# Attention values by one product of 128 rows, and a tower's weights issued after the small inputs

## The chip, the cores and the metric

The kernel runs on one core of a Trainium2 chip. The metric is the time of one execution on the device in microseconds; of several runs the median counts. Before the change the median of three runs is 4440.2 us (4437.23 to 4440.41).

The core's engines work side by side and meet at semaphores: PE (TensorE, matrix products; PEld is its loading of weights), DVE (VectorE), ACT (ScalarE), POOL (GpSimd) and SP (SyncE, which here only issues transfers). ACT and POOL issue transfers too. TensorE multiplies a stationary tile (the weights, rows by columns) by a moving tile that streams through; the result lands in PSUM, in banks of 512 floats per partition.

## The reference

2048 samples, each with 13 dense numbers and 26 table indices, give 39 rows of 64 numbers. A linear sum, a tower of three layers on the flat 2496 numbers, and three attention layers with a second tower behind them are added and go through a sigmoid.

```
def _interact(x, wq, wv, wr):
    b, f, e = x.shape                     # f = 39, e = 64
    d = e // H                            # H = 8
    q = jnp.einsum('bfe,oe->bfo', x, wq).reshape(b, f, H, d)
    v = jnp.einsum('bfe,oe->bfo', x, wv).reshape(b, f, H, d)
    scores = jnp.einsum('bihd,bjhd->bhij', q, q) / d ** 0.5
    attn = jax.nn.softmax(scores, axis=-1)
    out = jnp.einsum('bhij,bjhd->bihd', attn, v).reshape(b, f, e)
    return jax.nn.relu(out + jnp.einsum('bfe,oe->bfo', x, wr))

all_input = jnp.concatenate([dense_part, sparse_part], axis=1).reshape(b, -1)
linear_out = all_input @ lin_w.T + lin_b
dnn_out = _dnn(all_input, ...)            # 2496 -> 1024 -> 512 -> 256, relu
att = all_input.reshape(b, -1, E)
for i in range(ATT_LAYERS):               # 3
    att = _interact(att, att_wq[i], att_wv[i], att_wr[i])
att_out = _dnn(att.reshape(b, -1), ...)
return jax.nn.sigmoid(linear_out + dnn_out + att_out).squeeze()
```

## The kernel before

There are four stages, one behind the other: the first tower (`dnn_stage` with `pre` = "dnn", which also gathers the table rows, writes all rows to `x_rows` in DRAM and makes the linear sum), the attention, the second tower, and a short finish.

**The head of the first tower** (L459 to L523) is a block ahead of the loop over batches of 256 samples. SP issues five small loads, all counted on `small_in` (16 each, 80 when all have landed): the indices, the table's base rows, the dense numbers, the linear weights and `ident`. Behind them it issues the load of the dense embedding, which overwrites the indices' place and so waits for `idx_step` 2; then, after `zeros_ready`, four stores of zeros to the rows of `x_rows` past the last sample, whose source is `xT[:, HI]`; then `store_rows(0)`. ACT issues the tower's weights by `load_weights` (L206): eight tiles of 1280 KB, three biases, `w1`, `w2` and `w3`. Then it makes the high parts of the first two weight pieces (`high_piece`), waits for the stores of zeros, and makes the high parts of the turned rows (`high_rows`, into the same `xT[:, HI]`). DVE clears `xT[:, HI]` (L500), waits for `small_in` 80, makes row numbers in five steps, writes them to `rows_now`, multiplies the dense rows, writes `rows_next`, and makes the low parts (`low_piece`, `low_rows`). POOL issues 52 gathers of 128 rows for the first batch and, in `gather_next`, 13 for the second, one `DMA_INDIRECT` each; `gather_next` waits until the first half of the batch is turned and stored. PE turns the rows of each half once gathered. The loop starts when all engines have ended the block.

**The attention** works on units of 24 samples: 15 steps of 6 streams and 3 layers make 270 units. In a unit `x` holds 8 groups of 3 samples (117 = 3 * 39 columns), two halves of 4 groups one above the other in partitions 0 to 63 and 64 to 127. `pe_project` makes queries and residual, `pe_values` the values, `pe_turn` turns fresh rows of the first layer. Scores, shift and mixes run in banks of three (group, half of heads) pairs, 16 / 3 banks to a unit; the order on each engine is written out in Python, and three formulas (`project_at`, `turn_at`, `values_at`) say behind which bank's mixes a projection, a turn or the values of a unit stand on PE. Behind scores(b), PE does the shift of bank b - 2: it waits for POOL's diagonal (L1035), which waits for DVE's maxima (L988), which wait for the scores.

`pe_values` makes eight products with the stationary `x` of one group and one half (64 rows, 117 columns) and the moving weights `wv` (64 rows, 64 columns); the lower half goes to bank 0 of `psP`, the upper half to bank 1. `spread` (ACT) copies them three times, once for each sample of a group, into `v_sb`, scaled by a column that is one for that sample's rows and zero elsewhere. The mixes (L957) take `v_sb` of a group as stationary tile of 32 columns. `wv` holds the layer's weights twice, in partitions 0 to 63 and 64 to 127.

Of the kernel before, what the change touches and what calls it, by code (L numbers as in the profile page):

```python
# [29 lines left out]
F32 = mybir.dt.float32  # L30
# [6 lines left out]
P = 128  # L37
# [80 lines left out]
def dnn_stage(nc, sem, a, pre, rows_dram, first_row, total, ident, clear, lin_sum):  # L118
# [21 lines left out]
    with ExitStack() as ctx:  # L140
# [103 lines left out]
        def next_rows(n):  # L244
            nc.vector.tensor_copy(rows_next[:].unsqueeze(1), rows[:, bass.ds(n * Q, 1), 0:AHEAD]).then_inc(next_ready, 1)
# [214 lines left out]
        if gathers:  # L460
            with nc.Block() as block:
# [26 lines left out]

                @block.scalar
                def _(act):  # L490
                    load_weights(act)
                    for i in range(2):
                        high_piece(act, i)
                    act.wait_ge(zeros_stored, 16 * (-(-(rows_dram.shape[0] - B) // P)))
                    for pair in range(KH):
                        high_rows(act, pair)

                @block.vector
                def _(dve):
                    nc.vector.memset(xT[:, HI].bitcast(F32), 0.0).then_inc(zeros_ready, 1)  # L500
                    nc.vector.memset(ones[:], 1.0).then_inc(idx_step, 1)
                    dve.wait_ge(small_in, 80)
                    nc.vector.tensor_copy(idx_f, idx_in).then_inc(idx_step, 1)
# [12 lines left out]
                    dve.wait_ge(idx_step, 7)  # L516
                    dense_rows(dve, 0)
                    next_rows(1)
                    for i in range(2):
                        dve.wait_ge(w_hi, i + 1)  # L520
                        low_piece(i)
# [35 lines left out]
def attention_stage(nc, sem, a, x_dram, att_dram, ident, clear, F, K0, STEPS):  # L557
# [19 lines left out]
    with ExitStack() as ctx:  # L577
# [1 line left out]
        psum = lambda name, shape: ctx.enter_context(nc.psum_tensor(name, shape, F32))  # L579

        wqr = sb("wqr", [P, LAYERS, P])
        wv = sb("wv", [P, LAYERS, E])
        is_sample = sb("is_sample", [P, PACK])
        minus_diag = sb("minus_diag", [P, F])
        ones_raw = sb("ones_raw", [P, P])
# [114 lines left out]
        def pe_values(pe, ring, layer):  # L700

            for g in range(G4):
                for half in range(2):
                    rows = slice(64 * half, 64 * half + 64)
                    last = nc.tensor.matmul(psP[0:T, half, g * E:(g + 1) * E],  # L705
                                            x[ring][rows, g].rearrange("p s f -> p (s f)"),
                                            wv[rows, layer, :], start=True, stop=True)
                    if g == G4 - 1:
                        last.then_inc(v_done, 1)

        def act_take(act, ring):

# [8 lines left out]

        def spread(act, ring, k):

            dst = v_sb[:, ring].rearrange("p (b g) h c -> p b (g h) c", b=2)[:, :, :, k * D:(k + 1) * D]
            src = psP[0:T, :, 0:G4 * E].rearrange("p b (c d) -> p b c d", d=D)
            nc.scalar.activation(dst, src, ACT.Copy, scale=is_sample[0:T, k:k + 1]).then_inc(v_spread, 1)  # L726

        def blocks(t):
# [157 lines left out]
        with nc.Block() as block:  # L886
# [33 lines left out]
            def _(pe):  # L920
# [20 lines left out]
                for b in range(0, banks, 2):  # L941
# [8 lines left out]
                    for k in range(max(mixes_due(b), 0), max(mixes_due(b + 2), 0)):  # L950
                        u, g, hf = k // PARTS, k % PARTS // HALVES, k % HALVES
                        if k and k % PARTS == 0:

                            pe.wait_ge(o_copied, u)
                            pe.wait_ge(v_spread, PACK * u)
                        for q in range(QUADS):
                            last = nc.tensor.matmul(  # L957
                                psO[32 * q:32 * q + 32, hf, g * F:(g + 1) * F],
                                v_sb[:, u % V_RING, g, hf * QUADS + q, :],
                                e_sb[:, k // HALF % E_RING, k % HALF * QUADS + q, :], start=True, stop=True)  # L960
                        last.then_inc(mix_done, 1)
                    u = at(b, project_at)
# [161 lines left out]
def lay_out(inputs):  # L1124
# [24 lines left out]

    wq, wv, wr = (g[name].transpose(2, 0, 1) for name in ("att_wq", "att_wv", "att_wr"))  # L1150
    a["att_wqr"] = np.concatenate([np.concatenate([wq, wr], axis=2)] * 2).reshape(P, -1)
    a["att_wv"] = np.concatenate([wv, wv]).reshape(P, -1)
    a.update(constants(F))
    return {k: c(v) for k, v in a.items()}

# [14 lines left out]
```

## Time and profile before

| | us |
|---|---|
| median of three runs | 4440.2 |
| lowest and highest run | 4437.23, 4440.41 |
| the profiled execution, whole | 4465.75 |
| its span | 4463.6 |
| PE busy in it | 4074.8 (91%) |
| DVE busy | 2774.0 (62%) |
| POOL busy | 2338.1 (52%) |
| ACT busy | 2084.1 (47%) |

The profiled execution is one execution under the profiler; its span runs from the first to the last recorded instruction. Busy times are sums over the whole span, so they hide that the stages have different limits. In the trace's rows the first two numbers are start and length in us, then come engine, line, operation, the tiles written and read, how many instructions the row merges (x16), and in brackets the engine's idle time ahead of it and what ended it. An fp32 product is recorded as two matmuls and two weight loads.

### The profile page before, as it was taken

The page shows a single profiled execution, that of the slowest core. Times are in us where ns is not written, and L with a number is a line of the kernel's source. Part 1 is how long each engine was busy: PE and PEld are TensorE (multiplying, and loading weights), DVE is VectorE, ACT ScalarE, POOL GpSimd, SP SyncE. Part 2 cuts the span into 40 slices and gives each one's busy share as a digit, 9 for nine tenths or more (in the row PEclk, how much of TensorE's full clock was granted, in tenths as well). Part 3 has the DMA queues.
Part 4 walks back from the last instruction along what each step waited for, and adds up shares of the span by engine and source line. Part 5 has one row for each costly group of instructions (what it writes and reads, how often), then busy time and mean ns, then how long its engine had stood idle before and what let it go on. Part 6 is the DMA issues. An engine that isn't in the chain of part 4 may idle for free. (4 is left out here: it accounts for less than half of the span.)

```text
span 4463.6 us, 142161 instructions
## 1 busy us (share of the span) xinstructions
PE 4074.8 (91%) x60031; PEld 3487.5 (78%) x60031; DVE 2774.0 (62%) x3887; ACT 2084.1 (47%) x3553; POOL 2338.1 (52%) x2143
## 2 busy tenths in 40 slices
PE   0799998799999999999999999999999996999998
PEld 0788888677777777777777777777777776988998
DVE  1455554467777777777777777777777774333332
ACT  0333333255555555555555555555555553333332
POOL 4777776066656666566666656656566561000000
PEclk9999999899999999999999999999999998999999
DMA  5222222156666666667666676666666655001000
GB/s 194 52 49 56 45 58 44 40 126 140 152 145 147 154 144 149 148 146 153 141 152 145 147 154 139 154 139 151 150 144 153 140 141 196 23 23 46 23 23 1
DMA packets 928564, 505.22 MB, mean 113 GB/s; under 512 B 703860, under 2 KB 876868, under 8 KB 921460
## 3 DMA queue, kind: packets, MB, share of 16 engines
q1 hardware_dynamic: 910980, 470.03, 44.4%
q0 software_dynamic: 13728, 14.08, 2.3%
q10 hardware_dynamic: 3296, 13.12, 0.8%
q8 instruction: 415, 6.80, 0.6%
q14 instruction: 145, 1.19, 0.1%
HBM read 301.44 MB, written 195.53 MB: 111 GB/s over the span
## 5 line engine op out<-in xcount | busy, mean ns | idle before, releaser
L1035 POOL TENSOR_TENSOR m_diag<-m,minus_diag 117x468 fp32r<-117x468 f32 x1440 | 1531.2, 1068 | 1071.2 <-DVE m L988 1060.3
L929 PE MATMUL psS<-q_heads,q_bd 128*117 128x156 f32 x8640 | 1481.5, 306 | 24.3 <-PEq L91 14.9
L929 PEld LDWEIGHTS psS<-q_heads,q_bd 128*117 128x117 f32 x8640 | 1252.0, 181 | 260.7 <-issue 200.5
L988 DVE TENSOR_REDUCE m<-psS 117x12 f32<-117x468 f32 x1440 | 899.7, 630 | 569.9 <-PE psS L929 543.2
L1054 ACT ACTIVATE e_sb<-psS 117x468 f32<-117x468 f32 x1438 | 786.8, 563 | 594.0 <-PE psS L937 580.9
L937 PE MATMUL psS<-m_diag,ones_block 117*117 117x468 f32 x1438 | 695.7, 484 | 102.2 <-POOL m_diag L1035 93.1
L726 ACT ACTIVATE v_sb<-psP,is_sample 117x512 f32<-117x512 f32 x810 | 497.9, 685 | 242.0 <-PE psP L705 242.0
L225 POOL DMA_INDIRECT dnn_x<-in_table,dnn_rows_now x325 | 452.8, 1393 | 185.4 <-issue 96.6
L957 PEld LDWEIGHTS psO<-e_sb,v_sb 117*32 117x32 f32 x34432 | 408.1, 110 | 181.1 <-issue 176.0
L378 PE MATMUL dnn_ps<-dnn_xT,dnn_w_part 128*128 128x256 f32 (+1 forms) x3840 | 498.8, 291 | 54.2 <-PEq L91 54.2
L378 PEld LDWEIGHTS dnn_ps<-dnn_xT,dnn_w_part 128*128 128x128 f32 (+1 forms) x3840 | 481.4, 197 | 71.1 <-issue 55.0
L378 PE MATMUL att_ps<-att_xT,att_w_part 128*128 128x256 f32 (+1 forms) x3840 | 494.9, 290 | 24.8 <-PEq L91 24.8
L378 PEld LDWEIGHTS att_ps<-att_xT,att_w_part 128*128 128x128 f32 (+1 forms) x3840 | 477.3, 195 | 41.7 <-issue 25.6
L957 PE MATMUL psO<-e_sb,v_sb 117*32 117x39 f32 x34432 | 496.0, 206 | 1.9 <-issue 1.3
L750 DVE TENSOR_TENSOR mixed<-o_dense,qr 64x936 f32<-64x936 f32 x267 | 361.8, 1355 | 153.0 <-DMA o_dense<-o_rows 146.8
L718 ACT ACTIVATE qr<-psP 128x468 f32<-128x468 f32 x540 | 275.5, 563 | 382.0 <-PE psP L696 373.3
L336 DVE TENSOR_TENSOR att_w_part<-att_w_sb,att_w_part 128x1280 fp32r<-128x1280 f32 x128 | 191.0, 1493 | 361.6 <-ACT att_w_part L333 361.6
L937 PEld LDWEIGHTS psS<-m_diag,ones_block 117*117 117x117 f32 x1438 | 259.7, 181 | 149.2 <-POOL m_diag L1035 147.9
L333 ACT ACTIVATE dnn_w_part<-dnn_w_sb 128x1280 fp32r<-128x1280 f32 x128 | 163.0, 1274 | 382.6 <-PE dnn_ps L378 382.6
L333 ACT ACTIVATE att_w_part<-att_w_sb 128x1280 fp32r<-128x1280 f32 x128 | 162.9, 1274 | 367.6 <-PE att_ps L378 349.3
L705 PE MATMUL psP<-wv,x 64*117 64x64 f32 x4320 | 281.4, 270 | 22.7 <-ACT x L713 21.6
L696 PE MATMUL psP<-x,wqr 64*128 64x468 f32 x1080 | 287.7, 610 | 2.3 <-DMA minus_diag<-in_minus_diag 1.2
(68 smaller groups left out, 3213.7 us busy)
## 6 DMA issues: line engine op xcount, KB each, us to landing
q_heads<-q_rows SPq DMA_DIRECT2D x1080, 78.0 KB
o_rows<-o_back SPq DMA_DIRECT2D x267, 312.0 KB, 2.8
q_rows<-qr SPq DMA_DIRECT2D x540, 117.0 KB, 2.6
q_bd<-q_rows SPq DMA_DIRECT2D x810, 78.0 KB
o_dense<-o_rows SPq DMA_DIRECT2D x534, 117.0 KB
xt<-x_rows SPq DMA_DIRECT2D x180, 117.0 KB
att_rows<-x_out SPq DMA_DIRECT2D x174, 117.0 KB
x_rows<-dnn_x SPq DMA_DIRECT2D x16, 1248.0 KB, 4.6
```

The costliest lines, as they stand in the source:

```text
L225: nc.gpsimd.indirect_dma_start(out=x[:, q, (ND + n) * E:(ND + n + 1) * E], out_offset=None, in_=a["table"], in_offset=bass.IndirectOffsetO ...
L333: nc.scalar.activation(w_part[:, i % 2, HI], raw_piece(i), ACT.Copy).then_inc(w_hi, 1)
L378: last = nc.tensor.matmul(ps[:, t % 4, :], w_part[0:k, i % 2, wp, c - j * KH, :], xT[0:k, xp, c, :], start=(c == 0 and m == 0), stop=(c == ...
L696: nc.tensor.matmul(psP[:, half, 0:XN], wqr[rows, layer, :], x[ring][rows].rearrange("p g s f -> p (g s f)"), start=True, stop=True) \
L726: nc.scalar.activation(dst, src, ACT.Copy, scale=is_sample[0:T, k:k + 1]).then_inc(v_spread, 1)
L750: nc.vector.tensor_tensor(flat(mixed), o_dense[E:P].rearrange("p s x -> p (s x)"), flat(qr[s]), ALU.add) \
L929: last = nc.tensor.matmul(psS[0:T, b % RING, j * HC:(j + 1) * HC], q_bd[u % Q_RING][:, hf, g].rearrange("p s f -> p (s f)"), q_heads[u % Q ...
L937: nc.tensor.matmul(psS[0:T, b % RING, 0:HALF * HC], ones_block[0:T, 0:T], m_diag[:, b % RING].rearrange("p h f -> p (h f)"), start=False, ...
L957: last = nc.tensor.matmul(psO[32 * q:32 * q + 32, hf, g * F:(g + 1) * F], v_sb[:, u % V_RING, g, hf * QUADS + q, :], e_sb[:, k // HALF % E ...
L988: nc.vector.tensor_reduce(m[:, b % RING, :], psS[0:T, b % RING, 0:HALF * HC].rearrange("p (h f) -> p h f", h=HEADS), AX_X, ALU.max).then_i ...
L1035: nc.gpsimd.tensor_tensor(m_diag[:, b % RING], m[:, b % RING, :].unsqueeze(2).to_broadcast([T, HEADS, F]), minus_diag[0:T, :].unsqueeze(1) ...
L1054: nc.scalar.activation(e_sb[:, k % E_RING].rearrange("p h f -> p (h f)"), psS[0:T, k % RING, 0:HALF * HC], ACT.Exp, scale=SCALE) \
```

## The change

Two edits that have nothing to do with each other.

The values: `wv` becomes a tile of 128 by 128 per layer with the weights in the two diagonal blocks and zeros elsewhere. One product per group takes all 128 rows of `x` and gives both halves side by side, 128 columns, all in bank 0 of `psP`. `spread` then reads one bank, and `v_sb` keeps the groups in the order (group, half); the mixes look them up accordingly.

The head: ACT waits for `small_in` 80 before `load_weights`, and DVE's clearing of `xT[:, HI]` moves from the block's start to behind `next_rows(1)`.

```diff
                 @block.scalar
                 def _(act):
+                    act.wait_ge(small_in, 80)
                     load_weights(act)
...
                 @block.vector
                 def _(dve):
-                    nc.vector.memset(xT[:, HI].bitcast(F32), 0.0).then_inc(zeros_ready, 1)
                     nc.vector.memset(ones[:], 1.0).then_inc(idx_step, 1)
                     dve.wait_ge(small_in, 80)
...
                     dense_rows(dve, 0)
                     next_rows(1)
+                    nc.vector.memset(xT[:, HI].bitcast(F32), 0.0).then_inc(zeros_ready, 1)
                     for i in range(2):
                         dve.wait_ge(w_hi, i + 1)
                         low_piece(i)
...
-        wv = sb("wv", [P, LAYERS, E])
+        wv = sb("wv", [P, LAYERS, P])
...
             for g in range(G4):
-                for half in range(2):
-                    rows = slice(64 * half, 64 * half + 64)
-                    last = nc.tensor.matmul(psP[0:T, half, g * E:(g + 1) * E],
-                                            x[ring][rows, g].rearrange("p s f -> p (s f)"),
-                                            wv[rows, layer, :], start=True, stop=True)
-                    if g == G4 - 1:
-                        last.then_inc(v_done, 1)
+                last = nc.tensor.matmul(psP[0:T, A, g * P:(g + 1) * P], x[ring][:, g].rearrange("p s f -> p (s f)"),
+                                        wv[:, layer, :], start=True, stop=True)
+            last.then_inc(v_done, 2)
...
-            dst = v_sb[:, ring].rearrange("p (b g) h c -> p b (g h) c", b=2)[:, :, :, k * D:(k + 1) * D]
-            src = psP[0:T, :, 0:G4 * E].rearrange("p b (c d) -> p b c d", d=D)
+            dst = v_sb[:, ring].rearrange("p n h c -> p (n h) c")[:, :, k * D:(k + 1) * D]
+            src = psP[0:T, A, 0:GROUPS * E].rearrange("p (c d) -> p c d", d=D)
...
-                                v_sb[:, u % V_RING, g, hf * QUADS + q, :],
+                                v_sb[:, u % V_RING, g % G4 * 2 + g // G4, hf * QUADS + q, :],
...
-    a["att_wv"] = np.concatenate([wv, wv]).reshape(P, -1)
+    none = np.zeros_like(wv)
+    a["att_wv"] = np.concatenate([np.concatenate([wv, none], axis=2), np.concatenate([none, wv], axis=2)]).reshape(P, -1)
```

## Rows read from the trace of the kernel before

**Rows 1.** The page: span, and each engine's busy time, share and instructions.
```profile
span 4463.6 us, 142161 instructions
PE 4074.8 (91%) x60031; PEld 3487.5 (78%) x60031; DVE 2774.0 (62%) x3887; ACT 2084.1 (47%) x3553; POOL 2338.1 (52%) x2143
```
**Rows 2.** Busy times by stretch: bounds, length, engines, clock, DMA; head, then attention.
```profile
0.00:130.80 130.80, 9.02 (x40) 7.75 (x41) 18.79 (x26) 9.79 (x15) 62.78 (x69) 0.95 0.54 173
...
859.60:3722.00 2862.40, 2696.38 (x50270) 2194.16 (x50270) 2115.47 (x3051) 1578.38 (x2878) 1786.98 (x1710) 0.99 0.65 145
```
**Rows 3.** Timeline of 0 to 45 us, all engines: first issues, memset, first use of indices.
```profile
0.76 0.44 ACTq L210 DMA_DIRECT2D dnn_w_sb<-in_dnn_w  x1
0.76 0.45 SPq L464 DMA_DIRECT2D dnn_h<-in_sparse  x1
...
1.89 4.33 DVE L500 MEMSET dnn_xT<- 128x5120 f32 x1 [1.89 <-issue]
...
29.11 1.28 ACT L333 ACT_TABLE_LOAD   x1 [29.11 <-issue]
...
38.96 0.38 DVE L503 CAST dnn_h<-dnn_h 128x416 f32<-128x416 int32 x1 [32.74 <-DMA ident<-in_ident]
```
**Rows 4.** Transfers, 0 to 39 us: queue packets, MB, share; issues with us to landing.
```profile
q10 hardware_dynamic: 3296, 13.12, 86.4%
q1 hardware_dynamic: 4560, 0.41, 9.6%
...
dnn_h<-in_sparse SPq DMA_DIRECT2D x1, 208.0 KB, 29.5
...
ident<-in_ident SPq DMA_DIRECT2D x1, 64.0 KB, 4.7
```
**Rows 5.** Busy times by stretch, 10 to 15 us; last column GB/s.
```profile
10.00:15.00 5.00, 0.00 (x0) 0.00 (x0) 0.00 (x0) 0.00 (x0) 0.00 (x0) 1.00 1.01 418
```
**Rows 6.** Timeline, 42 to 131 us: gathers, DVE beside them, the loop's first products.
```profile
42.01 1.12 POOL L225 DMA_INDIRECT dnn_x<-in_table,dnn_rows_now  x1 [41.55 <-DVE dnn_rows_now L248]
...
43.52 1.96 DVE L252 TENSOR_TENSOR dnn_x<-dnn_h,dnn_dense_in 128x832 f32<-128x832 f32 x2 [1.79 <-DMA dnn_h<-in_embed]
...
49.48 0.95 POOL L225 DMA_INDIRECT dnn_x<-in_table,dnn_rows_now  x1 [0.31 <-issue]
...
123.16 0.94 POOL L225 DMA_INDIRECT dnn_x<-in_table,dnn_rows_next  x1 [0.30 <-issue]
...
130.80 62.11 PE L378 MATMUL dnn_ps<-dnn_xT,dnn_w_part 128*128 128x256 f32 x480 [16.95 <-PEq L91]
```
**Rows 7.** Transfers, 2000 to 2100 us: packets, MB and share of SP's queue.
```profile
q1 hardware_dynamic: 35454, 14.77, 69.9%
```
**Rows 8.** Timeline of PE, 2002 to 2007.5 us: turns, values, scores behind each.
```profile
2002.72 0.62 PE L688 MATMUL psP<-ident,xt 117*128 117x117 f32 x4
2003.18 0.97 PE L929 MATMUL psS<-q_heads,q_bd 128*117 128x156 f32 x6
...
2005.74 1.03 PE L705 MATMUL psP<-wv,x 64*117 64x64 f32 x16
2006.71 1.05 PE L929 MATMUL psS<-q_heads,q_bd 128*117 128x156 f32 x6
```
**Rows 9.** The page's groups: busy us, mean ns of one; the values.
```profile
L705 PE MATMUL psP<-wv,x 64*117 64x64 f32 x4320 | 281.4, 270 | 22.7 <-ACT x L713 21.6
```
**Rows 10.** Line 929, the scores: ns of one record, least, median, most.
```profile
L929 PE MATMUL psS<-q_heads,q_bd x8640: 292/297/612, 893.0 to 3713.4; 128*117 128x156 f32 x197
```
**Rows 11.** Line 378, the towers' weight products, by stretch: PE and PEld.
```profile
140.00:142.00 2.00, 2.00 (x18) 2.00 (x19) 1.00 0.16 34
140.00:143.00 3.00, 3.00 (x26) 3.00 (x27) 1.00 0.12 25
```
**Rows 12.** Waits of PE: us in total, times, longest.
```profile
PE psS L937 <- POOL m_diag L1035: 93.1, 111, 2.1
```
**Rows 13.** Timeline of PE, 1575 to 1582 us: a shift that waits.
```profile
1578.27 0.47 PE L937 MATMUL psS<-m_diag,ones_block 117*117 117x468 f32 x1 [0.73 <-POOL m_diag L1035]
```

## The prediction

> **What bounds the kernel now.** Read first the page's span and engine table, then the busy times by stage, then the two places that the change touches: the first 131 us engine by engine, and TensorE's order of work inside the attention stage. The page gives a span of 4463.6 us with TensorE busy for 91% of it [rows 1]. By stage [rows 2], TensorE is busy 9 us in the first 130.8 us and 2696 of the 2862 us of the attention stage. So there are two bounds. The head of the kernel is a chain without TensorE; the attention stage is TensorE's own order, where 270 units make their values in 4320 recorded matmuls, 16 a unit (each fp32 product is recorded twice) [rows 9].
>
> The chain of the head, step by step [rows 3]. SP starts issuing the five small inputs at 0.76 us, ACT the tower's weights at the same time. VectorE's first use of the indices is at 38.96 us, released by the landing of `ident`, the last of the five. The first gather follows at 42.01, 3.05 us later, and from there GpSimd issues one gather after the other until 124.10 (123.16 + 0.94); the loop's first product starts at 130.80 [rows 6]. All else in this stretch lies beside the gathers. So a microsecond taken from the landing of the small inputs is a microsecond of the span, as long as the gathers keep their pace.
>
> **Part 1, the weights behind the small inputs.** In the first 39 us the weights' queue held 86.4% of the DMA engines' time and the small inputs' queue 9.6%, for 4560 packets and 0.41 MB; the 208 KB of indices needed 29.5 us to land [rows 4], while 418 GB/s moved [rows 5]. With the weights held back, when does the fifth land? The trace does not show it alone, so two bounds. From below: five issues of 0.45 us [rows 3] begin the last at 0.76 + 4 x 0.47 = 2.6 us, and `ident` took 4.7 us under load [rows 4], so 7.4 us. From above: in an attention stretch the same queue moved 35454 packets in 100 us at 69.9% of the engines [rows 7], 507 per us at full share; 4560 of them take 9 us, and with 0.76 us ahead and half of `ident`'s 4.7 until packets move, 12 us; I allow 13. I take 10.5: 28.5 us earlier than 38.96, between 26 and 31.5.
>
> What that costs. ACT waits behind `small_in`, and all that ACT does in this block is queued behind: fourteen issues, the table load, two `high_piece`, then `high_rows`. Its issuing took from 0.76 to 29.11 us [rows 3], so it would end at 39, and later if the queue drains more slowly. The weights are 13.12 MB [rows 4], 31.4 us at 418 GB/s; the four stores of zeros, 400 rows of 2496 floats, 4.0 MB, add 9.6 us and the embedding 1. All has landed by 10.5 + 42 + 2 = 55 us, an estimate. ACT is free at about 50 and done with the two pieces at 54, where the gathers of the first half end at 49; the turning of that half is then some 5 us late. It is hidden: the second half's gathers go on until 80, and `gather_next` asks only for the first half's turns. If that cover were gone, the price would be those 5 us.
>
> The memset of 4.33 us [rows 3] moves from VectorE's wait, where it cost nothing, to behind `next_rows`, beside the gathers. Behind it stand `low_piece` and, through `zeros_ready`, SP's four stores, ahead of SP's stores of rows; the stores have 20 us until the first half is gathered. For the gathers there is a price: beside 4.84 us of VectorE's work (1.96 in the row at 43.52 and the 2.88 us that follow it) the first six gathers, 42.01 to 49.48, kept 1.49 us from start to start, and the 59 after them, to 123.16, kept 1.249 [rows 6]. That is 1.2 us lost for 4.84 us of work. For 4.33 more I charge 1.5, between 0 and 4.3 (it stops GpSimd wholly). Part 1 is worth 28.5 - 1.5 = 27 us, between 20 and 31.
>
> **Part 2, one product for both halves.** Before, 16 records a unit on two halves of 64 rows; after, 8 records of 128 rows and 128 columns. The values' first record starts at 2005.74 and the scores behind them at 2006.71: 0.97 us. Those six scores then take 1.05 us, the same six behind the turns, which also use all 128 rows, only 0.97 [rows 8]: behind a change of the array's shape the second product comes 0.08 us late, while its weights are loaded. The merged product moves this 0.08 from the scores to itself, since the mixes before it still use 32 columns; it does not go away. So the saving per unit is 0.97 - 8P, with P the spacing of the new records. No row shows P. Six scores of 156 columns take 0.97 us, the last lasting 0.297 [rows 8, 10]: (0.97 - 0.297)/5 = 0.1346 apart; for 128 columns 0.1104. That is the lower end. The towers' weight products, 128 weight columns and a moving tile that streams about as long as its weights load, stand further apart: 8 more records in one more microsecond, 0.125 [rows 11]. The merged product has 117 weight columns and is nearer to the scores, so I take 0.112: a saving of 0.97 - 0.896 = 0.074 us, 20 us over 270 units. The ends: 0.087 (23.5 us) and -0.03 (-8 us).
>
> Not all of it reaches the end. The attention stage's TensorE waits are for GpSimd's diagonal, 111 times, 93.1 us [rows 12]; where such a wait follows a values block and rests on work older than it, the saving turns into a longer wait. At most 111 of 270 units, at least none. In the stretches I followed, as at 1578.27 with 0.73 us [rows 13], the wait comes just ahead of the next values and rests on scores issued after the last ones, so it moves along. I keep 85%: 17 us.
>
> **What costs nothing.** `spread` reads the same 512 numbers, now from one bank; the order of `v_sb` is only an address for the mixes; `wv` grows from 96 to 192 KB in a load made once, ahead of four constants, with under a microsecond at stake.
>
> The sum against the profiled execution: 4465.75 - 27 - 17 = 4421.8 us, of which 4463.6 was the span. The median of the runs, 4440.2, lies 25.6 us below the profiled one; the same 44 us off it give 4396.
>
> **Rivals.**
> (a) *The merged records stand 0.12 to 0.13 us apart.* The values then give 0 to -19 us before the 85%; 0.121 is where they give nothing. For it: the towers' products with a weight load as long as the stream. Against: 156 columns at 0.135. Time 4413 to 4432, 4419 where 0.125 holds through.
> (b) *The weights slow the gathers.* The gathers that ran beside 4 MB of zeros kept 1.49 us and not 1.249. If that was the transfers' doing and not VectorE's, about 42 us of full queues cover 28 gathers and cost 6.7 us in place of 1.2, so 5.5 of the 27 are gone: 4402. Against: inside the loop gathers slow beside VectorE's work too, without heavy transfers. The Trainium skill (DMA: Bandwidth & Descriptors, Queues, rings and completion order) says that a DMA engine serves its queues in turn, packet by packet; by that rule the small inputs starved as the trace shows, 29.5 us for 208 KB, and the gathers' packets would now wait the same way behind the weights'.
> (c) *The small inputs are slow by themselves,* 4560 packets under 512 bytes; then ACT's wait only delays the weights and part 1 gives nothing: 4440 - 17 = 4423. Against: 9.6% of the engines' time.
> (d) *Slower: what a pair of halves streams sets the spacing.* The two halves run side by side, a pair every 0.97/8 = 0.121 us for 64 columns. If the columns set that, 128 columns take 0.242, and a unit costs 8 x 0.242 - 0.97 = 0.97 us more: +262 us, 4440 - 27 + 262 = 4675. It decides against the change from P = 0.134 on, where 270 x (8P - 0.97) passes 27 us. Against: the scores with 156 columns at 0.1346; a pair with 64 is thus set by something else, the load of its 117 weight columns. The Trainium skill (TensorEngine Tiling, Theoretical Speedup) promises up to twice the rate from two tiles of 64 rows; by that rule this change gives it away, and half of each new product multiplies zeros.
>
> **How the numbers follow.** Forecast (parts 1 and 2 as summed, (b) being within its range): 0.70, 4396, own range 4383 to 4410. (a) 0.17; (c) 0.06; (a) and (c) together, 4446 or so, 0.03; (d) 0.04. A measurement here can tell about 0.2% from no change, 9 us, so 4431 to 4449 counts as the same. Faster 0.90, same 0.06, slower 0.04. The low end 4380 is 31 + 23.5 us and a little over for waits that shrink along; the high end 4424 takes in (c) and most of (a).
>
> **What would show it.** In the profile after: VectorE's first cast near 10 us and the first gather near 13.5 (part 1; if the cast is early but the loop's first product is not 25 to 28 us earlier, (b)); ACT's first weight issue behind 10 us; 2160 records of values, eight starting 0.11 us apart; the scores behind them taking 0.97 us where they took 1.05; the attention stage some 17 us shorter; the time waited for GpSimd's diagonal not grown by more than a few us. The prediction is wrong if the six scores stay at 1.05, if eight records fill the 0.97 us again, or if the small inputs still land after 20 us.

## The result and the profile after

The changed kernel takes 4389.6 us, the median of four runs (4386.49 to 4394.08), beside 4440.3 us for the kernel before in four runs of the same session (4437.23 to 4443.49). The ratio is 0.9886, 95% interval 0.9869 to 0.9904: 50.8 us less. The forecast was 4396, 44 us less, and its range, 4380 to 4424, holds the time. The profiled execution took 4394.08 us.

The page of the changed kernel, span and engines, answers to [rows 1]. TensorE lost 34.6 us of busy time and 2160 instructions, and the span lost 71.7 us. The span overstates the gain: the profiled execution of before lay 25.4 us above its median, that of after 4.5 above its own, and 71.7 less 20.9 is the 50.8 of the timed runs. The profile of before was not taken beside these runs.

```profile
span 4391.9 us, 137841 instructions
PE 4040.2 (92%) x57871; PEld 3472.0 (79%) x57871; DVE 2766.3 (63%) x3887; ACT 2077.8 (47%) x3553; POOL 2329.0 (53%) x2143
```

The timeline of the first 20 us (start, length, engine, line, operation, tiles, count, idle time ahead and its releaser) answers to [rows 3]. The indices are used at 7.19 us and no longer at 38.96, and ACT's first weight issue stands at the same 7.19. The memset is now at 18.03, and the gathers beside it go on at their pace.

```profile
0.76 0.45 SPq L464 DMA_DIRECT2D dnn_h<-in_sparse  x1
1.26 1.38 SPq L465 DMA_DIRECT2D dnn_table_base<-in_table_base  x1
...
5.31 0.43 SPq L468 DMA_DIRECT2D ident<-in_ident  x1
7.19 0.41 ACTq L210 DMA_DIRECT2D dnn_w_sb<-in_dnn_w  x1
7.19 0.38 DVE L503 CAST dnn_h<-dnn_h 128x416 f32<-128x416 int32 x1 [6.31 <-DMA ident<-in_ident]
...
10.25 1.12 POOL L225 DMA_INDIRECT dnn_x<-in_table,dnn_rows_now  x1 [9.79 <-DVE dnn_rows_now L248]
...
17.13 0.94 POOL L225 DMA_INDIRECT dnn_x<-in_table,dnn_rows_now  x1 [0.30 <-issue]
18.03 4.33 DVE L519 MEMSET dnn_xT<- 128x5120 f32 x1 [1.00 <-issue]
18.38 0.95 POOL L225 DMA_INDIRECT dnn_x<-in_table,dnn_rows_now  x1 [0.30 <-issue]
19.63 0.94 POOL L225 DMA_INDIRECT dnn_x<-in_table,dnn_rows_now  x1 [0.30 <-issue]
```

The transfers of the first 12 us (issue, KB, us to landing) answer to [rows 4]: the 208 KB of indices landed in 3.3 us where they took 29.5, `ident` in 1.9 where it took 4.7. Below them stand the busy times of 20 to 45 us (last columns: clock, DMA share, GB/s): the weights moved at 417 GB/s beside 21 gathers.

```profile
dnn_h<-in_sparse SPq DMA_DIRECT2D x1, 208.0 KB, 3.3
...
ident<-in_ident SPq DMA_DIRECT2D x1, 64.0 KB, 1.9
```
```profile
20.00:45.00 25.00, 0.00 (x0) 0.00 (x0) 2.36 (x1) 0.00 (x0) 18.90 (x21) 1.00 1.01 417
```

The timeline again, 45 to 100 us, answers to [rows 6]: ACT issues until 48.80 and is late with `high_rows` (52.46), which nobody waits for; the last gather starts at 91.62, the loop's first product at 99.27, where it stood at 130.80.

```profile
48.83 1.28 ACT L333 ACT_TABLE_LOAD   x1 [48.83 <-issue]
...
49.76 2.82 PE L298 MATMUL dnn_psT<-ident,dnn_x 128*128 128x128 f32 x12 [49.76 <-DMA dnn_x<-in_table,dnn_rows_now]
...
52.08 1.66 POOL L225 DMA_INDIRECT dnn_x<-in_table,dnn_rows_now  x1 [0.30 <-issue]
52.46 1.55 ACT L314 ACTIVATE dnn_xT<-dnn_psT 128x512 fp32r<-128x512 f32 x3
...
91.62 0.94 POOL L225 DMA_INDIRECT dnn_x<-in_table,dnn_rows_next  x1 [0.30 <-issue]
...
99.27 0.98 PE L378 MATMUL dnn_ps<-dnn_xT,dnn_w_part 128*128 128x256 f32 x3 [16.91 <-PEq L91]
```

For the values, the page's group answers to [rows 9] and a stretch of TensorE's timeline to [rows 8]. There are 2160 records, 307.6 us of busy time where 4320 had 281.4; records overlap, so what counts is the distance between starts. From the values' first start (2038.65) to that of the scores behind them (2039.61) is 0.96 us, before 0.97; but the six scores behind them now take 0.97 us, before 1.05. So the block of values itself got no shorter; all that was gained shows in the scores behind it.

```profile
L704 PE MATMUL psP<-wv,x 128*117 128x128 f32 x2160 | 307.6, 286 | 22.7 <-ACT x L710 21.6
```
```profile
2037.97 0.47 PE L934 MATMUL psS<-m_diag,ones_block 117*117 117x468 f32 x1 [0.73 <-POOL m_diag L1032]
2038.37 0.35 PE L954 MATMUL psO<-e_sb,v_sb 117*32 117x39 f32 x16
2038.65 1.13 PE L704 MATMUL psP<-wv,x 128*117 128x128 f32 x8
2039.61 0.97 PE L926 MATMUL psS<-q_heads,q_bd 128*117 128x156 f32 x6
```

The waits (total us, times, longest) answer to [rows 12]: TensorE's wait for GpSimd's diagonal is 91.9 us, before 93.1. The other two, TensorE's for `q_heads` and SP's for the landing of `o_rows`, return in the experiments.

```profile
PE psS L934 <- POOL m_diag L1032: 91.9, 118, 2.3
...
PE psS L926 <- DMA q_heads<-q_rows: 8.6, 12, 2.4
```
```profile
SPq L904 <- DMA o_rows<-o_back: 125.8, 128, 3.0
```

### The profile page after: what moved, and what is told of

Same layout as the page of the kernel before. It is cut to its first block and busy times, and to the rows that moved or that the text cites. A ratio compares the mean times of both kernels' runs of the same rounds, so it can differ in the third digit from the quotient of the medians.

```text
span 4391.9 us, 137841 instructions
## 1 busy us (share of the span) xinstructions
PE 4040.2 (92%) x57871; PEld 3472.0 (79%) x57871; DVE 2766.3 (63%) x3887; ACT 2077.8 (47%) x3553; POOL 2329.0 (53%) x2143
## 5 line engine op out<-in xcount | busy, mean ns | idle before, releaser
L926 PE MATMUL psS<-q_heads,q_bd 128*117 128x156 f32 x8640 | 1443.5, 302 | 23.1 <-PEq L91 14.5
L934 PE MATMUL psS<-m_diag,ones_block 117*117 117x468 f32 x1438 | 691.5, 481 | 100.9 <-POOL m_diag L1032 91.9
L378 PE MATMUL dnn_ps<-dnn_xT,dnn_w_part 128*128 128x256 f32 (+1 forms) x3840 | 500.7, 292 | 52.5 <-PEq L91 52.5
L704 PE MATMUL psP<-wv,x 128*117 128x128 f32 x2160 | 307.6, 286 | 22.7 <-ACT x L710 21.6
L336 DVE TENSOR_TENSOR dnn_w_part<-dnn_w_sb,dnn_w_part 128x1280 fp32r<-128x1280 f32 x128 | 190.9, 1492 | 173.4 <-ACT dnn_w_part L333 173.4
```

The lines of the kernel that those rows point to most:

```text
L336: nc.vector.tensor_tensor(w_part[:, i % 2, LO], raw_piece(i), w_part[:, i % 2, HI].bitcast(F32), ALU.subtract).then_inc(w_ready, 1)
L378: last = nc.tensor.matmul(ps[:, t % 4, :], w_part[0:k, i % 2, wp, c - j * KH, :], xT[0:k, xp, c, :], start=(c == 0 and m == 0), stop=(c == ...
L926: last = nc.tensor.matmul(psS[0:T, b % RING, j * HC:(j + 1) * HC], q_bd[u % Q_RING][:, hf, g].rearrange("p s f -> p (s f)"), q_heads[u % Q ...
L934: nc.tensor.matmul(psS[0:T, b % RING, 0:HALF * HC], ones_block[0:T, 0:T], m_diag[:, b % RING].rearrange("p h f -> p (h f)"), start=False, ...
```

## The experiments

They ran in four sessions on different chips, and the kernel before took 4480.1, 4476.2, 4475.3 and 4417.6 us in them. So ratios are compared, each with the kernel before of its own session.

| kernel | session | median us | ratio | interval |
|---|---|---|---|---|
| head_only | 1 | 4444.5 | 0.9917 | 0.9903 to 0.9930 |
| wait_only | 1 | 4445.7 | 0.9916 | 0.9901 to 0.9931 |
| clear_only | 1 | 4483.7 | 1.0008 | 0.9999 to 1.0018 |
| values_only | 1 | 4462.5 | 0.9954 | 0.9941 to 0.9968 |
| values_five | 2 | 4462.4 | 0.9971 | 0.9959 to 0.9982 |
| values_64 | 2 | 4421.6 | 0.9877 | 0.9860 to 0.9893 |
| after_again | 3 | 4433.1 | 0.9898 | 0.9882 to 0.9915 |
| store_late | 3 | 4552.8 | 1.0172 | 1.0155 to 1.0189 |
| store_late_halves | 3 | 4578.5 | 1.0223 | 1.0199 to 1.0247 |
| act_moves | 4 | 4407.9 | 0.9976 | 0.9965 to 0.9988 |
| act_moves_halves | 4 | 4430.5 | 1.0027 | 1.0014 to 1.0039 |

For the attention one more table, worked out from the traces: the time from the first product of one unit's values to that of the next, by the unit's place k in the 18 units of a step (6 streams by 3 layers), as a mean over steps 2 to 15, in us.

| kernel | k = 6, 7, 8 | sum of k = 6 to 16 | sum of the other seven | sum of k = 0 to 4 and 15 to 17 |
|---|---|---|---|---|
| before | 8.01, 10.63, 11.40 | 109.84 | 78.62 | 87.15 |
| head_only | 8.01, 10.64, 11.40 | 109.83 | 79.22 | 87.69 |
| store_late_halves | 8.01, 10.62, 11.41 | 109.91 | 88.53 | 94.51 |
| act_moves_halves | 7.99, 10.68, 11.31 | 109.81 | 77.98 | 86.53 |
| the change | 7.92, 10.53, 11.39 | 108.93 | 76.68 | 85.07 |
| after_again | 7.91, 10.59, 11.21 | 108.85 | 79.83 | 88.18 |
| values_only | 7.91, 10.53, 11.33 | 108.87 | 79.29 | 87.69 |
| store_late | 7.92, 10.58, 11.32 | 108.93 | 87.88 | 93.84 |
| act_moves | 7.91, 10.59, 11.22 | 108.78 | 77.16 | 85.59 |
| values_five | 8.13, 10.81, 11.43 | 111.15 | 79.21 | 87.80 |
| values_64 | 7.85, 10.50, 11.23 | 108.20 | 78.94 | 87.23 |

The first four have the values in halves, the next five merged. The last column is the group of eight that the expectations speak of; the eleven and the seven part the units more sharply.

### The two parts, each alone

**head_only**: the values' part is taken back.

```diff
-                last = nc.tensor.matmul(psP[0:T, A, g * P:(g + 1) * P], x[ring][:, g].rearrange("p s f -> p (s f)"),
-                                        wv[:, layer, :], start=True, stop=True)
-            last.then_inc(v_done, 2)
+                for half in range(2):
+                    rows = slice(64 * half, 64 * half + 64)
+                    last = nc.tensor.matmul(psP[0:T, half, g * E:(g + 1) * E],
+                                            x[ring][rows, g].rearrange("p s f -> p (s f)"),
+                                            wv[rows, layer, :], start=True, stop=True)
...
```

> The kernel before with the head's edit alone (ACT's wait and the memset behind next_rows); the values stay on two halves. Theory: the head is worth what the changed kernel's loop start shows, 99.27 in place of 130.80, so 31.5 us, and the two parts add up: 4409, and the attention stage as long as before. Rival: part of the head's gain is given back later (the weights land late, the first batch waits): above 4415.

**values_only**: the head's part is taken back.

```diff
                 @block.scalar
                 def _(act):
-                    act.wait_ge(small_in, 80)
                     load_weights(act)
...
                 @block.vector
                 def _(dve):
+                    nc.vector.memset(xT[:, HI].bitcast(F32), 0.0).then_inc(zeros_ready, 1)
...
                     next_rows(1)
-                    nc.vector.memset(xT[:, HI].bitcast(F32), 0.0).then_inc(zeros_ready, 1)
```

> The kernel before with the values' edit alone; the head as before. Theory: records 0.109 apart save 0.97 - 0.872 = 0.098 us a unit, 26 us over 270 units, of which 70 to 100% reach the end: 4414 to 4421. By difference (50.8 us in all less 31.5 of the head) 4421. Rival: the attention stage of the profiled executions, shorter by 40 us, is the true size: 4400.

The head alone is worth 0.83% (37 us; the interval reaches down to 31), the values alone 0.46% (20.6 us; 14 to 26). The loop's first product stood at 99.79 us in head_only and at 130.8 in values_only, so the trace shows 31 us for the head. Both parts together gave 1.14% (0.96 to 1.31) and, in session 3, 1.02% (0.85 to 1.18), where the two alone add to 1.29%. The larger share is the head's. The rival to values_only, 40 us as between the two profiles, is refuted: on the chip of session 1 the attention, from the first values of its first unit to those of its last, took 2836.5, 2844.4 and 2846.1 us in the traces of the three kernels with halves and 2822.4 in values_only.

**wait_only** and **clear_only** split the head: the first has ACT's wait alone, the second the memset's move alone, both with the values in halves.

```diff
                 @block.scalar
                 def _(act):
+                    act.wait_ge(small_in, 80)
                     load_weights(act)
```
```diff
-                    nc.vector.memset(xT[:, HI].bitcast(F32), 0.0).then_inc(zeros_ready, 1)
                     nc.vector.memset(ones[:], 1.0).then_inc(idx_step, 1)
...
                     next_rows(1)
+                    nc.vector.memset(xT[:, HI].bitcast(F32), 0.0).then_inc(zeros_ready, 1)
```

> The kernel before with ACT's wait alone; the memset stays ahead of VectorE's wait, where it ends at 6.2 us, before the small inputs land. Theory: the wait does it all, 4409, and moving the memset is worth nothing. Rival: the early stores of zeros (they can start behind the embedding's issue, near 8 us) hold up the embedding or the gathers by some us: 4412 to 4418.

> The kernel before with the memset moved alone; the weights still go out at once. Theory: the small inputs land near 39 us as before, the memset of 4.33 us beside the gathers costs nothing: 4440. Rival, as the prediction charged it: gathers slow beside it by 1.5 us or up to 4.3: 4442 to 4445, and the first gathers further apart than 1.25 us while it runs.

The wait carries the whole gain of the head: 0.9916 without the memset's move, 0.9917 with it, the loop's start at 99.62 and 99.79 us. The rival, early stores of zeros that cost some us, does not show. The move alone starts the loop at 136.3, 5.5 us late; its ratio, up to 1.0018, leaves room for that. The 5.5 us stand in one row of its timeline: the third gather took 7.39 us where its neighbours took 0.94 to 1.1, over the memset and into the `low_piece` directly behind it.

```profile
44.55 7.39 POOL L225 DMA_INDIRECT dnn_x<-in_table,dnn_rows_now  x1 [0.30 <-issue]
45.45 4.33 DVE L518 MEMSET dnn_xT<- 128x5120 f32 x1 [1.01 <-issue]
49.70 2.82 DVE L336 TENSOR_TENSOR dnn_w_part<-dnn_w_sb,dnn_w_part 128x1280 fp32r<-128x1280 f32 x2
...
52.24 1.10 POOL L225 DMA_INDIRECT dnn_x<-in_table,dnn_rows_now  x1 [0.30 <-issue]
```

**clear_again** is the same kernel once more, on another chip, to see whether that row comes back.

> clear_only once more, for one look: there the third gather took 7.39 us, from before the memset to behind it. Theory: a gather that is under way when the memset begins is held until VectorE's work is done, so again one gather of 4 to 8 us. Rival: chance, all gathers near 1 us.

It came back, with 7.39 us again, in one execution of 4488.2 us.

```profile
44.89 7.39 POOL L225 DMA_INDIRECT dnn_x<-in_table,dnn_rows_now  x1 [0.30 <-issue]
45.79 4.33 DVE L518 MEMSET dnn_xT<- 128x5120 f32 x1 [1.01 <-issue]
50.03 2.82 DVE L336 TENSOR_TENSOR dnn_w_part<-dnn_w_sb,dnn_w_part 128x1280 fp32r<-128x1280 f32 x2
```

In both runs the gather was about to end when the memset began, 0.90 us behind the gather's start, and ended some 0.8 us behind the first of the two `low_piece` instructions (49.70 + 1.41 = 51.11, end 51.94; 51.44, end 52.28). In the changed kernel a gather stood in just the same way to the memset (17.13 and 18.03) and took 0.94 us, the gathers that start inside the memset keep 1.25 us from start to start, and `low_piece` comes only at 51.42, 29 us behind it; a gather beside it takes 1.66 us and ends 0.9 us behind the first of the two. In all traces gathers that run beside `low_piece` alone take up to 2.25 us, those beside `low_rows` 0.94 to 0.96. So the memset alone does not hold a gather and a `low_piece` does. Why a `low_piece` that begins 4.2 us after the gather should have ended holds it through the memset as well stays open.

The Trainium skill (SBUF — State Buffer, SBUF: two separate sides) says that a VectorE operation in a two-port mode, or with two SBUF inputs against a GpSimd operation that reads SBUF, shuts GpSimd out for its whole length if it starts first. The rows agree for the gathers beside `low_piece`, whose two inputs lie in SBUF, beside `low_rows`, which has one of them in PSUM, and beside the memset, which has none. The gather of 7.39 us started ahead of both operations and was held all the same, which the rule does not explain.

### What sets the values' spacing, and what of it reaches the end

**values_five** makes one of the four products of a unit twice, ten records a unit and not eight.

```diff
-            for g in range(G4):
+            for g in [0] + list(range(G4)):
```

> The changed kernel with the first group's product made twice (same place, same numbers): ten records a unit in place of eight. This doses the values block: 2 x 0.109 = 0.218 us more a unit, 59 us over 270. If all of it reaches the end: 4389.6 + 59 = 4448. If a part is taken up by waits that shrink, as the prediction's 85% has it: 4440. If half: 4419.

**values_64** keeps 128 rows and streams 64 columns.

```diff
-        def pe_values(pe, ring, layer):
+        def pe_values(pe, ring, layer, cols=E):
...
-                last = nc.tensor.matmul(psP[0:T, A, g * P:(g + 1) * P], x[ring][:, g].rearrange("p s f -> p (s f)"),
-                                        wv[:, layer, :], start=True, stop=True)
+                last = nc.tensor.matmul(psP[0:T, A, g * P:g * P + cols], x[ring][:, g].rearrange("p s f -> p (s f)"),
+                                        wv[:, layer, 0:cols], start=True, stop=True)
...
-                pe_values(pe, 0, 0)
+                pe_values(pe, 0, 0, P)
```

> The changed kernel with only the first 64 of the 128 columns streamed (in all units but the first of the kernel), so the values of the upper groups' halves are left out; same number of records and weight loads. If the streamed columns set the spacing: 0.055 us, 8 x 0.054 = 0.43 us less a unit, 117 us: near 4273. If the load of 117 weight columns sets it as soon as the stream is shorter: 0.10 us, 0.07 less a unit, at most 19 us: 4370 to 4385. The second is expected.

The starts of single records, as medians over the units, show where the saving comes from, in us:

| | before, two halves | the change | values_64 |
|---|---|---|---|
| first pair or product to the second | 0.151 | 0.204 | 0.151 |
| each further one | 0.103 | 0.109 | 0.103 |
| the last one to the first score | 0.19 | 0.11 | 0.10 |
| first score to the second | 0.228 | 0.133 | 0.180 |
| each further score | 0.133 | 0.133 | 0.133 |

The busy times of one block, cut behind its second pair (before) or product (after) and near its end, show the spacing: 10 more records, five pairs, in 0.51 us, and 6 more products in 0.65.

```profile
2005.74:2005.92 0.18, 0.18 (x4) 0.18 (x4) 1.00 1.09 319
2005.74:2006.43 0.69, 0.69 (x14) 0.69 (x14) 1.00 0.78 219
```
```profile
2038.64:2038.87 0.23, 0.22 (x2) 0.23 (x3) 1.00 0.97 216
2038.64:2039.52 0.88, 0.87 (x8) 0.88 (x8) 1.00 1.06 255
```

So the merged products stand no closer than the pairs did. What went away is what it cost to pass from the values to the scores: 0.08 us ahead of the first score and 0.095 behind it. Half of that is given back, 0.05 from the first merged product to the second and 0.04 by the six further ones. With 128 rows and 64 columns, in values_64, the 0.08 is gone too and 0.047 of the 0.095 is left, so the first goes with the change from 64 rows to 128, the second only in part. At 128 columns the columns set the spacing: 0.109 / 128 and, in the scores, 0.133 / 156 are both 0.85 ns a column. At 64 they don't: half of the columns buys 0.006 us. The load of the 117 weight columns would be such a floor, but no run changed it, so that is argued and not shown.

The table of the periods shows what of that reaches the end. In eleven units of 18 (k = 6 to 16) the sums form groups: 109.78 to 109.91 us with halves (wait_only, clear_only and clear_again, which the table leaves out, included), 108.78 to 108.93 merged, 111.15 with ten records, 108.20 with 64 columns. So an edit of the values moves these units by its own size: the merging by 0.97 us a step (0.088 a unit), two records more by 2.3 (0.21), 64 columns less by 0.65 (0.06). The other seven follow no such order, and lie 3.2 us apart in two executions of the changed kernel on different chips (76.68 and 79.83).

Over 15 steps the eleven units make 2.3 x 15 = 35 us for the two records more and 0.65 x 15 = 10 for the 64 columns less. Beside after_again the ratios say 0.73% (33 us) and 0.21% (9 us). They compare sessions 2 and 3, so they bear it out and don't prove it. Of the 59 us that values_five was expected to cost when all of it reaches the end, 33 did, its case of half; values_64 came out as its second theory had it.

The Trainium skill (TensorEngine Tiling, Theoretical Speedup) promises up to twice the rate from tiles of 64 rows. The rows agree: two products of 64 rows took 0.103 us, as long as one of 128 rows and 64 columns in values_64. But the merged product does the work of both in 0.109, so the doubling was worth 0.006 us a pair here, less than the way from the pairs to the scores cost.

### Why seven units do not follow

**after_again**, **store_late** and **store_late_halves** test whether SP's store of finished rows stands in the chain of these units. The store moves from ahead of the reads of a unit to behind them, with the merged values and with the halves.

```diff
-                    if u >= LAG and is_out(u - LAG):
-                        sp.wait_ge(out_ready, outs(u - LAG))
-                        store_out(sp, step(u - LAG) * STEP + stream(u - LAG) * CHUNK + BEHIND, outs(u - LAG - 1) % 2)
                     if 0 <= u - 2 < added:
...
                         read_q(sp, (u + 2) % Q_RING, u % 2)
+                    if u >= LAG and is_out(u - LAG):
+                        sp.wait_ge(out_ready, outs(u - LAG))
+                        store_out(sp, step(u - LAG) * STEP + stream(u - LAG) * CHUNK + BEHIND, outs(u - LAG - 1) % 2)
```

> The changed kernel once more, beside the others of this group on one chip. Expected 0.9886 of the kernel before, as measured the first time. If the two parts alone add up as they did on the other chip (0.9917 and 0.9954), 0.987.

> The changed kernel with SP's stores of finished rows moved behind the unit's reads (read_o and read_q) in SP's order. Theory: ten units of a step are TensorE's alone and pass the values' saving on in full, the eight others, 85 to 88 us a step, wait for the chain add, relu, store, read of the next unit's mixes, add; with the store out of this chain the eight get shorter by 2 to 5 us a step, 30 to 75 us in all: 0.972 to 0.982 of before. Rival: these units are bound by SP's issuing as such or by the transfers, and the order changes nothing: 0.9886.

> The kernel before with the head's edit and the stores moved as in store_late; values on two halves. Beside store_late it gives the values' worth where that chain is shorter. Theory: store_late is faster by nearly all of 270 x 0.098 = 26 us. Rival: again only 17 to 20 us of it.

My theory fell: the later store costs 2.7%, 120 us (4433.1 to 4552.8). SP's wait for the landing of `o_rows` grew from 130.7 us in 129 waits (after_again) to 449. By SP's order the store had stood in the shadow of that landing, and behind the reads it stands in the way of the next unit's write; that is argued.

```profile
SPq L901 <- DMA o_rows<-o_back: 449.3, 213, 5.1
```

The whole price lies in the seven units: 87.88 - 79.83 = 8.05 us a step, 121 us. Two things make it up. TensorE's idle time in them grew from 7.4 to 12.3 us a step, 72 us. And TensorE's granted clock, 1.00 (2.4 GHz) in the eleven units of every trace, falls to 0.50 (1.2 GHz) in stretches of 3.4 or 6.8 us that all begin in the seven: 123 us in all here, 31 in after_again, so 46 us of work more is lost. One such fall, in TensorE's timeline and by the busy times with the clock in the third column from the end: behind a wait of 3.03 us the values take 1.72 us where the changed kernel showed 1.13.

```profile
1277.51 0.47 PE L934 MATMUL psS<-m_diag,ones_block 117*117 117x468 f32 x1 [3.03 <-POOL m_diag L1032]
...
1278.18 1.72 PE L704 MATMUL psP<-wv,x 128*117 128x128 f32 x8
```
```profile
1278.57:1281.98 3.41, 3.41 (x16) 3.34 (x15) 1.62 (x3) 1.94 (x4) 1.80 (x2) 0.50 0.93 134
```

**act_moves** and **act_moves_halves** take both, the stores and the loads of fresh rows, off SP altogether.

```diff
                 @block.sync
                 def _(sp):
...
-                        load_xt(sp, stream(k), (step(k) + 1) * STEP + stream(k) * CHUNK)
...
-                        store_out(sp, step(u - LAG) * STEP + stream(u - LAG) * CHUNK + BEHIND, outs(u - LAG - 1) % 2)
...
                 @block.scalar
                 def _(act):
...
+                        if step(u + 3) + 1 < STEPS:
+                            load_xt(act, stream(u + 3), (step(u + 3) + 1) * STEP + stream(u + 3) * CHUNK)
+                    u = at(b - 4, add_at)
+                    if u is not None and u >= LAG and is_out(u - LAG):
+                        act.wait_ge(out_ready, outs(u - LAG))
+                        store_out(act, step(u - LAG) * STEP + stream(u - LAG) * CHUNK + BEHIND, outs(u - LAG - 1) % 2)
...
```

> Both edits of the change, and in the attention stage the loads of fresh rows (L647) and the stores of finished rows (L654) are issued by ACT and no longer by SP: a load right behind ACT's copy of the turned rows, a store four banks behind its unit's last addition. Nothing else of SP's order is altered, and no work is left out. What is asked: are the eight units of a step that do not follow TensorE's work (k = 0 to 4 and 15 to 17; 85 to 88 us in the changed kernel) bound by SP's own sequence of issues and landing waits? Theory A (they are): these eight carry six loads and six stores of 1.0 to 1.4 us of SP's time each; with them gone the eight fall toward TensorE's pace (eight times a steady mean of about 10.05 is 80 us), that is by 3 to 7 us a step, 45 to 100 us over 15 steps, a ratio of 0.967 to 0.98 against the kernel before, where the change alone has 0.989 to 0.990. Theory B (the transfers themselves, their landing, bind the eight units): the sum of the eight stays within 1.5 us of 87 and the ratio at 0.986 to 0.993. Theory C (issues on ACT hold back its exponentials, as a millisecond of TensorE's waits would show): the eight grow, ratio 1.00 or above, and the waits of the mixes for ACT grow by over 60 us. The ten steady units stay at 100.5 by all three.

> The same with the values still in two halves (the head's edit is in, the values' edit is not), so that the pair of runs gives the worth of the values' edit in the order in which ACT issues loads and stores. By theory A the values' edit is worth more here than on the original order (there 0.39 to 0.46%, 17.6 to 20 us): up to 270 times 0.098, 26 us, 0.6%. By B as there, 16 to 20 us. Steady units 101.3 a step here, 100.5 with the edit.

The waits of act_moves, of SP's queue and of TensorE:

```profile
SPq L897 <- DMA o_rows<-o_back: 436.8, 266, 4.7
```
```profile
PE psS L927 <- POOL m_diag L1025: 56.8, 91, 1.4
...
PE psS L919 <- DMA q_heads<-q_rows: 47.0, 45, 3.0
```

Theory A fell: the ratio is 0.9976, and the eight units are no shorter than they were in other executions (85.59 and 86.53, beside 85.07 to 88.18). What SP no longer spends on issues it waits for the landing of `o_rows`, 436.8 us in 266 waits, that is in nearly every unit. TensorE's waits change their name, not their sum, beside the changed kernel's: the diagonal's are 35 us shorter (91.9 and 56.8), those for `q_heads` 38 longer (8.6 and 47.0). Theory C's sign is not there either, no wait of TensorE for ACT grew. That points to theory B's mechanism, the transfers' landing, but B's number is missed too: by B the ratio should have been 0.986 to 0.993. Between after_again's ratio and this one lie 0.8 points, which the move costs or that chip withholds; which of the two stays open, since the change alone was not run there.

The pairs also price the values' edit in other orders: 0.51% with the late store (22.8 us) and 0.51% with ACT's issues (22.6 us), about 0.3 and 0.2 points uncertain, beside 0.46% alone on the old order. What binds the seven units is thus narrowed, not settled: taking SP's issues of loads and stores away did not shorten them, as far as executions on different chips tell; the landing of `o_rows` and `q_rows` is what SP then waits for, and no run changed those transfers themselves.

## Why the prediction was right

**The landing of the small inputs.** This was the main term, and it was undersized: 28.5 us, measured 31.8 (38.96 to 7.19). The lower bound, 7.4 us, was missed by 0.2 and the value taken, 10.5, by 3.3. The bound had two errors that nearly cancel. The fifth issue began at 5.31 us and not at 2.6, since two of the issues took 1.38 and 2.10 us; `ident` then landed in 1.9 us and not in the 4.7 that it took under load. The upper bound took the pace of a queue in the attention stage, and was far off: 4560 packets landed within 6.4 us of the first issue (at most 4432 of them under 512 bytes, and not all as (c) says). Rival (c), small inputs slow by themselves, is thereby refuted. The step that failed is the choice of the middle between the bounds.

**The gathers and the memset.** I charged 1.5 us; the whole train of gathers took 82.3 us (10.25 to 92.56) where it had taken 82.1 (42.01 to 124.10), so 0.2 us were lost in all. The loss of 1.49 in place of 1.249 us a gather beside VectorE's earlier work was real, but that work (L252) reads two tiles in SBUF and a memset none, and I carried the price over. It was luck, too, that the memset and `low_piece` stand 29 us apart in the changed kernel: back to back, as in clear_only, the same move costs 5.5 us, which is over my 4.3. Rival (b) is refuted: beside 417 GB/s of weights the gathers kept 1.25 us. With that the rule of one packet from each queue in turn, which I had set beside (b) from the Trainium skill (DMA: Bandwidth & Descriptors, Queues, rings and completion order), is neither confirmed nor denied for gathers: what was lost by packets did not reach their pace. It fits the small inputs, 29.5 us beside the weights and 3.3 alone.

**What the wait delays.** ACT's issuing ended at 48.8 us (forecast: about 50), its two pieces at 52.5 (54), the first half's gathers were in at 49.7 (49), so its turning was some 3 us late (5), and nobody waited for it. This step held.

**The spacing P.** Forecast 0.112 us, bounds 0.1104 and 0.125; measured 0.109, just under the lower bound, which came from the scores, and by the scaling with the columns that the bound assumed. The reading that the 0.08 us behind a change of the array's shape moves from the scores to the first merged product held: first to second 0.204 us, scores 0.97 and not 1.05. The saving is 0.97 - 8 x 0.109 = 0.098 us a unit, where I had 0.074; the periods of the units that follow show 0.088. One reading was wrong: a pair of halves stood 0.103 us behind the last one and not 0.97/8 = 0.121, since the 0.97 also held 0.05 us at the first pair and 0.09 ahead of the first score. As 0.97 is the whole block, the sum did not suffer by it, but the gain is not a closer spacing, as 0.97 - 8P reads, it is the shorter way into the scores. Rivals (a) and (d) are refuted; the time that (a) gives for 0.125 should have been 4420 and not 4419.

**What reaches the end.** I kept 85% because in the stretches I followed GpSimd's waits moved along with the values. Between the two profiles those waits did not grow (93.1 to 91.9 us), but these were not taken side by side. On one chip TensorE's waits for the diagonal and for `q_heads` together did: from 103 to 113 us in the three kernels with halves to 122 in values_only, from 109 (clear_again) to 126 (after_again), from 98 to 104 in the act_moves pair. So a saving that turns into a longer wait, the step's own mechanism, took 6 to 19 us and not 3. Against it stands a term that I had at nothing: the time at the lower clock was 51 to 61 us with halves and 14 to 31 merged on the same chips, which at half speed is worth some 10 to 19 us. Both lie in the group of seven units in each step; for the eleven others the trace shows the saving, 0.97 x 15 = 15 us. The timed gain of the values alone is 20.6 (14 to 26), and my 17 lies within it by luck: too small a saving, too large a share and a clock left out met there.

**The sum.** 27 and 17 were forecast; the head gave 31 us by the trace and 37 by the timed ratio, the values 21 alone. Those 6 us between the head's trace and its ratio, and the 0.15 to 0.27 points by which the whole is less than the two parts, are small beside what the seven units differ by between executions (3.2 us a step, 47 in all). That they come from there was only argued. The two traces of the changed kernel bear it out: of the 44.0 us between their spans 41.8 lie in the attention.

## What to carry to other kernels

Small inputs that start a long chain should not share the DMA engines with megabytes that are needed later: hold the large loads back until the small ones have landed, and see who is queued behind the wait. Price a narrower or wider product by the distance between starts and by what a change of the array's shape costs on both sides of it, not by busy time: here busy time rose for the same work while the span fell. And before counting a saving 270 times, list the periods of the units: an edit of 0.09 us can show in eleven of 18, while in the rest waits and the granted clock decide.

## What the runs showed of the hardware

- One gather with a memset and a `low_piece` back to back behind its start took 7.39 us, on two chips; with the memset alone behind it 0.94, as did gathers that start inside the memset. I had expected at most the memset's 4.33.
- Behind products of another shape the second product stands 0.151 us behind the first with 64 moving columns, 0.204 with 128, 0.228 with 156 (the scores behind the halves), where further ones stand 0.103, 0.109 and 0.133 apart.
- The kernel before took 4417.6 to 4480.1 us by chip. The eleven units kept their sums to within 0.15 us in all traces with the same values, so the difference would have to lie in the other seven or outside the attention; the kernel before itself was traced on one chip only.
